# Layer 3's distance decay: the linear part through four empty rows of the head strips, the diagonal blocks by identity products, the tables made on GpSimd

## The chip, the cores and the metric

The kernel runs on one core of a Trainium2 chip. The metric is the device time of one execution in microseconds; the times shown are those of three runs. One more execution was taken with the hardware profiler, and all rows come from it.

## The reference

Four layers work in turn on x, four sequences (lanes) of 256 tokens and 128 features. Each layer has a cross attention on ctx with 16 heads of 8 features, and then a layer of 8 experts with a router; both are added to x behind a tanh gate. The score term differs by layer: in layers 0 and 1 a mask, in layer 2 a window of 4 positions, in layer 3 a decay with the distance of the two positions:

```python
scores = jnp.einsum('bhqd,bhkd->bhqk', Q, K) / jnp.sqrt(jnp.float32(Dk))
pos = jnp.arange(S, dtype=jnp.float32)
decay = -time_decay * jnp.abs(pos[:, None] - pos[None, :])
scores = scores + decay[None, None, :, :]
attn = jax.nn.softmax(scores, axis=-1)
```

The experts of layers 0, 1 and 3 have 512 hidden units (relu, gelu, relu), those of layer 2 are gated ones of 128 hidden units with a ninth, shared expert.

## The kernel before

**Staging.** There are 16 phases, layer times lane (n = 4 x layer + lane). A slot of the outer loop runs the attention of phase a = slot beside the experts of phase f = slot - 2, in ten steps s = 0 to 9; prev = slot - 1 and nxt = slot + 1 are finished and begun in it. So slots 12 to 15 hold layer 3's attention; slots 12 and 13 run beside layer 2's gated experts, slots 14 and 15 beside layer 3's own. In slots 0 and 1 there are no experts yet. Every engine has its own queue, in an order written out by hand, and semaphores between them.

**One attention phase.** Queries and keys are projected, each split in a high and a low part in the rounded type fp32r, and spread on strips of 32 rows, one head each (spread_q, spread_k), where rows 0 to 23 hold three products of the parts. Rows 24 and 25 of the key strips are ones (ones_rows, added in copy_k_stack, line 976); against them stand the negative row maximum's high and low parts. Rows 26 to 31 are zero. In steps 0 to 7 TensorE makes the scores of two heads, queries on partitions, for the maximum (max_scores, line 526, bank smax); VectorE adds the mask or table and takes row maxima (reduce_max, line 1008), and every second step splits four heads' maxima into max_parts (split_max, line 1025: lines 1032 and 1034). TensorE turns them (turn_max, line 546), VectorE adds them to q_stack, which gives qm_stack (add_max, line 1037). Two steps later exp_scores (line 557) makes the scores again, keys on partitions: first the bias by score_bias (line 248) into the bank sexp, by a product of the identity with a table, and on it the product of k_stack and qm_stack. ScalarE takes the exponential (line 816) and TensorE multiplies by v (times_v). In step 8 kv_project(nxt) waits for all four qm_stack of the phase.

**Layer 3's table.** score_bias issues for each head two identity products of 512 columns, one with decay_hi and one with decay_lo; that is four a step and 128 in all. reduce_max adds decay, in full precision.

**Making the tables.** GpSimd makes the integer distances (line 446). VectorE makes band, decay, decay_hi and decay_lo in make_decay (line 984), in slot 0 at step 7, ahead of add_max of step 8. dist and dist_neg lie in the hidden tile of the experts, so ScalarE's first hidden units (line 847) wait for decay_made, as exp_scores does from layer 2 on.

**GpSimd's queue.** Before the loop constants and lane 0's masks; in slot 0 the other lanes' masks, scalings (L454, L460), at step 5 rstd of the next phase's norm (lines 407 and 410), at step 6 x_res (line 421). In slots 1 to 4 at step 2 the masks of layer 1, at step 5 rstd(an), at step 6 x_res and rstd(fn). VectorE's normalise (line 943) takes them at steps 6 and 7. In step 9 ScalarE writes normed_hi (copy_turned_high, line 791).

Of the kernel before, what the change touches and what calls it, by code (L numbers as in the profile page):

```python
# [81 lines left out]
def flamingo_layers(nc, ins, out):  # L82
    ctx = ExitStack()
    with ctx:
# [6 lines left out]
        def sem(name):  # L91
# [37 lines left out]
        decay_hi = sb("decay_hi", [P, TT, S], F32R)  # L129
        decay_lo = sb("decay_lo", [P, TT, S], F32R)  # L130
# [29 lines left out]
        dist, dist_neg = hidden[:, 0, TT:2 * TT, :], hidden[:, 1, 0:TT, :]  # L160
        pre_act = sb("pre_act", [P, 2, 2, S])
# [39 lines left out]
            sem("iota_made"), sem("dist_made"), sem("decay_made"), sem("tanh_made"), sem("v_set"))  # L201

# [45 lines left out]
        def score_bias(eng_mm, bank, lane, layer):  # L248

            if layer == 3:  # L250
                eng_mm(bank, ident_r[:, :], decay_hi[:, :, :].rearrange("p t n -> p (t n)"), start=True, stop=False,
                       skip_group_check=True)
                eng_mm(bank, ident_r[:, :], decay_lo[:, :, :].rearrange("p t n -> p (t n)"), start=False, stop=False,
                       skip_group_check=True)
# [71 lines left out]
        with nc.Block(no_gpsimd_drain=True) as block:  # L326
# [64 lines left out]
            def _(pool):  # L391
# [20 lines left out]

                def residual_with_bias(n):
# [32 lines left out]
                pool.iota(iota_i, [[P, TT], [-1, S]], base=0, channel_multiplier=1).then_inc(iota_made, 1)  # L446
                for slot in range(PHASES + LAG):
                    a, f, nxt, prev = phases(slot)
                    for s in range(SLOT_STEPS):
# [19 lines left out]
                        if s == 6 and prev is not None:  # L469
                            rstd(fn, prev)  # L470


            @block.tensor
            def _(pe):
# [71 lines left out]
                def turn_max(n, g):  # L546
                    pe.wait_ge(ident_made, 3)
                    pe.wait_ge(max_lo, GROUPS * n + g + 1)
                    if filling(n) and GROUPS * n + g:
                        pe.wait_ge(qm_ready, GROUPS * n + g)  # L550
# [6 lines left out]
                def exp_scores(n, s):  # L557
                    layer, b = n // LANES, n % LANES
                    pe.wait_ge(ident_made, 4)
                    if layer < 2:  # L560
                        pe.wait_ge(mask_made, masks_for(n))
                    else:
                        pe.wait_ge(decay_made, TT + 3)
# [207 lines left out]
            def _(act):  # L771
# [19 lines left out]
                def copy_turned_high(n):  # L791
                    if n // LANES != 2:
                        act.wait_ge(fn.turned, n + 1)
                        act.activation(normed_hi[:, :], hbank[:, 1, 0:S], ACT.Copy).then_inc(turned_hi, 1)
# [44 lines left out]
                def hidden_units(n, e):  # L839
                    layer, done = n // LANES, experts_before(n) + e  # L840
                    for u in range(2):
                        act.wait_ge(up_psum, 2 * done + u + 1)
                        if layer == 0:
                            if done >= 2:
                                act.wait_ge(y_psum, done - 1)
                            elif u == 0:
                                act.wait_ge(decay_made, TT + 3)
# [81 lines left out]
            def _(dve):  # L929
# [46 lines left out]
                def copy_k_stack(n):  # L976
                    dve.wait_ge(k_spread, n + 1)
                    if n >= 2:
                        dve.wait_ge(exp_psum, STEPS * (n - 1))
                    dve.tensor_scalar(k_stack[:, n % 2, :, :].rearrange("p g n -> p (g n)"),  # L980
# [3 lines left out]
                def make_decay():  # L984

                    dve.wait_ge(iota_made, 1)
                    dve.tensor_copy(dist, iota_i).then_inc(dist_made, 1)
                    dve.wait_ge(dist_made, 1)
                    dve.tensor_scalar(dist_neg, dist, -1.0, None, ALU.mult).then_inc(dist_made, 1)
                    dve.wait_ge(dist_made, 2)  # L990
                    dve.tensor_tensor(dist, dist, dist_neg, ALU.max).then_inc(dist_made, 1)
                    dve.wait_ge(dist_made, 3)
                    for t in range(TT):
                        lo, n = window(2, t)
                        dve.tensor_scalar(band[:, t, :], dist[:, t, lo:lo + n], float(WINDOW), -BIG, ALU.is_gt, ALU.mult)\
                           .then_inc(decay_made, 1)
                    dve.wait_ge(w_small, SMALL)
                    dve.tensor_scalar(dist_neg, dist, time_decay[:, 0:1], -1.0, ALU.mult, ALU.mult)\
                       .then_inc(dist_made, 1)
                    dve.wait_ge(dist_made, 4)  # L1000
                    dve.tensor_copy(decay[:, :, :], dist_neg).then_inc(decay_made, 1)
# [357 lines left out]
```

## Time and profile before

| | us |
|---|---|
| median of 3 runs | 879.49 |
| lowest, highest | 875.42, 886.49 |
| the profiled execution | 882.35 |
| its span, first to last instruction | 880.5 |
| mean granted clock of TensorE | 0.953 of full |

In the span there are 18207 instructions. Starts are in microseconds from the span's start; the difference of 1.85 us between the execution and its span lies around it. Durations of TensorE's products overlap, since the next one enters while the last one drains, so the distance of two starts tells what a product takes of the queue. The page's slices are a fortieth of the span, 22 us each.

### The profile page before, as it was taken

Reading aid. Unit: us, or ns where it says so; the run is one execution under the profiler, and the core shown is the slowest. Engines: PE = TensorE matmul, PEld = TensorE weight load, DVE = VectorE, ACT = ScalarE, POOL = GpSimd, SP = SyncE. Lnnn points to the kernel's source line nnn. Section 1 sums busy time; section 2 is a strip of 40 time slices with the busy share of each in tenths; the row PEclk is TensorE's granted clock in tenths of the full one; section 3 lists DMA queues with packets and bytes.
Section 4 is the critical chain, followed back from the end, with each engine's and each line's share of the span. In section 5 each row is a group of like instructions: output and inputs, shape, how many; then the busy total and the mean of one; then the engine's idle time right before and its main releaser. Section 6 shows DMA issues by size and latency. Waiting matters only on the chain.

```text
span 880.5 us, 18207 instructions
## 1 busy us (share of the span) xinstructions
PE 780.0 (89%) x6320; PEld 618.2 (70%) x6320; DVE 601.0 (68%) x2473; ACT 439.6 (50%) x898; POOL 78.7 (9%) x132
## 2 busy tenths in 40 slices
PE   3677999999999898898888888889798999999997
PEld 2343687888878676676777876667565678787987
DVE  4666656666667798895987967878786865554332
ACT  1242435344445697795886852423232344544543
POOL 4702102011000000000010100101010101000000
PEclk9966999999999999998999996999898999999999
DMA  6636000100001130000000000100000000000000
GB/s 161 192 85 187 26 1 13 38 1 1 2 2 48 49 97 1 2 1 2 1 2 1 1 2 25 49 1 2 0 2 1 1 2 1 8 1 2 7 7 8
DMA packets 22153, 22.74 MB, mean 26 GB/s; under 512 B 3104, under 2 KB 15920, under 8 KB 22064
## 3 DMA queue, kind: packets, MB, share of 16 engines
q1 hardware_dynamic: 22064, 21.57, 8.7%
q8 instruction: 53, 0.87, 0.4%
q14 instruction: 36, 0.29, 0.1%
HBM read 21.04 MB, written 0.52 MB: 24 GB/s over the span
## 4 chain that ended last, share of the span: by engine, by line
PE 61%; DVE 18%; ACT 10%; issue 6%; DMA 2%; SPq 2%; POOL 1%; ACTq 0%; DVEq 0%
PE ybank L476 17%; PE hbank L476 15%; PE sexp L476 10%; PE smax L476 10%; PE cbank L476 5%; DVE smax L1021 5%; ACT gelu_t L863 4%; ACT pre_act L863 3%; DVE hidden L1162 3%; DVE acc L1191 2%; DMA up_in<-in_up_w 1%; PE cbank L602 1%; DVE row_max L1021 1%; DVE qm_stack L1041 1%; ACT probs L816 1%
## 5 line engine op out<-in xcount | busy, mean ns | idle before, releaser
L816 ACT ACTIVATE probs<-sexp 128x1024 f32<-128x1024 f32 x96 | 99.0, 1031 | 115.0 <-PE sexp L476 109.3
L476 PE MATMUL ybank<-down_a,hidden 128*128 128x128 f32 x1024 | 129.4, 279 | 1.6 <-DVE acc L1191 1.6
L476 PEld LDWEIGHTS ybank<-down_a,hidden 128*128 128x128 f32 x1024 | 119.2, 192 | 8.1 <-issue 2.3
L476 PE MATMUL hbank<-normed_hi,up_hi 128*128 128x256 f32 x384 | 116.0, 302 | 5.0 <-ACT gelu_t L863 4.2
L1021 DVE CUSTOM_DVE_ANT_0 smax<-smax,mask 128x256 f32<-128x256 f32 x224 | 88.0, 455 | 38.8 <-PE smax L476 31.0
L476 PE MATMUL hbank<-normed_lo,up_hi 128*128 128x256 f32 x384 | 107.2, 279 | 0.0
L476 PE MATMUL hbank<-normed_hi,up_lo 128*128 128x256 f32 x384 | 107.1, 279 | 0.0
L1191 DVE SCALAR_TENSOR_TENSOR acc<-ybank,gate_use,acc 128x128 f32<-128x128 f32 x224 | 67.8, 344 | 43.9 <-PE ybank L476 43.5
L476 PEld LDWEIGHTS hbank<-normed_hi,up_hi 128*128 128x128 f32 x384 | 72.3, 188 | 12.3 <-issue 8.8
L476 PEld LDWEIGHTS sexp<-qm_stack,k_stack 32*128 32x128 f32 x512 | 40.8, 197 | 48.7 <-issue 44.9
L476 PE MATMUL ybank<-down_b,hidden 128*128 128x128 f32 x512 | 66.5, 284 | 7.6 <-issue 7.2
L476 PEld LDWEIGHTS hbank<-normed_lo,up_hi 128*128 128x128 f32 x384 | 72.3, 188 | 0.0
L476 PEld LDWEIGHTS hbank<-normed_hi,up_lo 128*128 128x128 f32 x384 | 72.0, 188 | 0.0
L1021 DVE DVE_READ_ACCUMULATOR2_ANT row_max<- 128x1 f32 x512 | 71.6, 140 | 0.0
L853 ACT ACTIVATE hidden<-hbank,hid_bias 128x256 f32<-128x256 f32 x128 | 50.2, 476 | 41.5 <-PE hbank L476 41.5
L476 PE MATMUL smax<-k_stack,q_stack 32*128 32x256 f32 x480 | 63.5, 341 | 8.3 <-DVE qm_stack L1041 3.7
L476 PEld LDWEIGHTS ybank<-down_b,hidden 128*128 128x128 f32 x512 | 61.6, 197 | 12.2 <-issue 11.1
L476 PE MATMUL sexp<-qm_stack,k_stack 32*128 32x256 f32 x512 | 68.3, 346 | 0.0
L476 PE MATMUL cbank<-probs,v_cols 128*32 128x256 f32 (+1 forms) x1024 | 67.4, 383 | 0.0
L1021 DVE CUSTOM_DVE_ANT_0 smax<-smax,decay 128x256 f32<-128x256 f32 x128 | 50.3, 455 | 23.4 <-PE smax L476 23.2
L863 ACT ACTIVATE pre_act<-hbank,hid_bias 128x256 f32<-128x256 f32 x128 | 54.3, 484 | 19.4 <-DVE hidden L1162 15.3
L848 ACT ACTIVATE hidden<-hbank 128x512 f32<-128x512 f32 x64 | 37.8, 598 | 44.0 <-PE hbank L476 41.0
(177 smaller groups left out, 1446.6 us busy)
## 6 DMA issues: line engine op xcount, KB each, us to landing
up_in<-in_up_w SPq DMA_DIRECT2D x24, 256.0 KB, 2.6
pre_act<-in_mask SPq DMA_DIRECT2D x16, 256.0 KB, 2.9
glu_w<-in_glu_w SPq DMA_DIRECT2D x3, 512.0 KB, 5.2
x<-in_x SPq DMA_DIRECT2D x4, 128.0 KB, 2.3
ctx_t<-in_ctx_t SPq DMA_DIRECT2D x4, 128.0 KB, 2.5
out<-x SPq DMA_DIRECT2D x4, 128.0 KB, 1.8
wk<-in_wk SPq DMA_DIRECT2D x1, 256.0 KB, 3.0
wv<-in_wv SPq DMA_DIRECT2D x1, 256.0 KB, 3.4
```

Of the source, the lines that this page charges most:

```text
L476: return nc.tensor.matmul(o, lhs, rhs, **kw)
L602: last = nc.tensor.transpose(cbank[:, (2 * t + g) * P:(2 * t + g + 1) * P], sums[:, u, first:first + P], ident[:, :])
L816: last = act.activation(probs[:, k % PROBS, :, :, :].rearrange("p j t n -> p (j t n)"), sexp[:, :, :].rearrange("p j n -> p (j n)"), ACT.Exp)
L848: act.activation(hidden[:, done % 2, 2 * u:2 * u + 2, :].rearrange("p c n -> p (c n)"), hbank[:, u, :], ACT.Relu).then_inc(hid_ready, 1)
L853: last = act.activation(hidden[:, done % 2, 2 * u + c, :], hbank[:, u, c * S:(c + 1) * S], ACT.Relu, bias=hid_bias[3][:, e, 2 * u + c:2 * ...
L863: last = act.activation(to[:, u, c, :], hbank[:, u, c * S:(c + 1) * S], func, bias=hid_bias[1][:, e, 2 * u + c:2 * u + c + 1])
L1021: last = dve.tensor_tensor_reduce(scores, scores, bias, 1.0, -3.0e38, ALU.add, ALU.max, row_max[:, 2 * s + j, t:t + 1])
L1041: dve.tensor_tensor(qm_stack[:, g % 2, :], turn_bank(n), q_stack[:, g, :].bitcast(F32), ALU.add)\
L1162: dve.scalar_tensor_tensor(out=hidden[:, done % 2, 2 * u:2 * u + 2, :], in0=gelu_t[:, u, :, :], scalar=1.0, in1=pre_act[:, u, :, :], op0=A ...
L1191: last = dve.scalar_tensor_tensor(out=o, in0=y, scalar=g, in1=o, op0=ALU.mult, op1=ALU.add)
```

## The change

Written without the absolute value, the decay is linear on each side of the diagonal. With queries of tile t and keys of tile u, the two blocks with t and u different lie wholly on one side; the two diagonal blocks need a correction, there called bend: -2 d max(distance, 0) in a block, d being time_decay.

- score_bias: in layer 3 the two identity products of a head read bend_hi and bend_lo, 256 columns instead of 512, and write only blocks 0 and 3 of the four 128-column blocks of the bank.
- The linear part comes in through rows 26 to 29 of the strips: copy_k_stack in layer 3 adds key_rows (128 x 256, for all four groups) instead of ones_rows, as a tensor_tensor; set_token_cols writes token_cols into four columns of max_parts, once, in slot 12 at step 0, and turn_max from phase 12 on waits for it (cols_made). q_stack's rows there stay zero, so max_scores doesn't change; it still uses decay through reduce_max.
- make_decay moves from VectorE (slot 0, step 7) to GpSimd (slot 0, step 6, after x_res): 31 instructions, each waiting for the one before. It waits for mark_rows, two small reductions of VectorE in the old place. It uses normed_hi as scratch, so copy_turned_high waits for decay_made, and so does reduce_max at step 0 in layers 2 and 3. A second iota makes the key positions.

```diff
@@ score_bias
             if layer == 3:
-                eng_mm(bank, ident_r[:, :], decay_hi[:, :, :].rearrange("p t n -> p (t n)"), start=True, stop=False,
-                       skip_group_check=True)
-                eng_mm(bank, ident_r[:, :], decay_lo[:, :, :].rearrange("p t n -> p (t n)"), start=False, stop=False,
-                       skip_group_check=True)
+                near = bank.rearrange("p (b n) -> p b n", n=P)[:, 0:4:3, :]
+                eng_mm(near, ident_r[:, :], bend_hi[:, :, :], start=True, stop=False, skip_group_check=True)
+                eng_mm(near, ident_r[:, :], bend_lo[:, :, :], start=False, stop=False, skip_group_check=True)
@@ gpsimd
+                def make_decay():
+                    steps = [0]
+                    def done(i):
+                        i.then_inc(dist_made, 1)
+                        steps[0] += 1
+                        pool.wait_ge(dist_made, steps[0])
+                    pool.wait_ge(iota_made, 2)
+                    pool.wait_ge(rows_made, 2)
+                    d = time_decay[:, 0:1]
+                    halves = [slice(t * P, (t + 1) * P) for t in range(TT)]
+                    done(pool.tensor_copy(dist, iota_i))
+                    done(pool.tensor_scalar(dist_neg, dist, -1.0, None, ALU.mult))
+                    done(pool.tensor_scalar(token_pos[:, :], dist[:, :, P], d, None, ALU.mult))
+                    for away in (dist, dist_neg):
+                        done(pool.tensor_scalar(away, away, 0.0, None, ALU.max))
+                    for t, away in enumerate((dist, dist_neg)):
+                        done(pool.tensor_scalar(bend[:, halves[t]], away[:, t, halves[t]], -2.0, None, ALU.mult))
+                    done(pool.tensor_scalar(bend, bend, d, None, ALU.mult))
+                    both = bend.rearrange("p (t n) -> p t n", n=P)
+                    done(pool.tensor_copy(bend_hi[:, :, :], both))
+                    done(pool.tensor_tensor(bend_lo[:, :, :], both, bend_hi[:, :, :].bitcast(F32), ALU.subtract))
+                    done(pool.memset(token_cols[:, :, 0:2].bitcast(F32), 1.0))
+                    done(pool.tensor_copy(token_cols[:, :, 2], token_pos[:, :]))
+                    done(pool.tensor_tensor(token_cols[:, :, 3], token_pos[:, :], token_cols[:, :, 2].bitcast(F32),
+                                            ALU.subtract))
+                    done(pool.tensor_tensor(dist, dist, dist_neg, ALU.add))
+                    for t in range(TT):
+                        lo, n = window(2, t)
+                        done(pool.tensor_scalar(band[:, t, :], dist[:, t, lo:lo + n], float(WINDOW), -BIG, ALU.is_gt, ALU.mult))
+                    done(pool.tensor_scalar(dist_neg, dist, d, None, ALU.mult))
+                    done(pool.tensor_scalar(decay[:, :, :], dist_neg, -1.0, None, ALU.mult))
+                    done(pool.tensor_copy(key_rows[:, :], pos_i))
+                    done(pool.tensor_scalar(key_rows[:, :], key_rows[:, :], d, None, ALU.mult))
+                    done(pool.tensor_copy(normed_hi[:, :], key_rows[:, :]))
+                    done(pool.tensor_tensor(bend, key_rows[:, :], normed_hi[:, :].bitcast(F32), ALU.subtract))
+                    done(pool.tensor_scalar(bend, bend, slope_rows[:, 1:2], None, ALU.mult))
+                    done(pool.tensor_scalar(key_rows[:, :], normed_hi[:, :].bitcast(F32), slope_rows[:, 0:1], None, ALU.mult))
+                    done(pool.tensor_tensor(key_rows[:, :], key_rows[:, :], bend, ALU.add))
+                    done(pool.tensor_scalar(key_rows[:, P:S], key_rows[:, P:S], -1.0, None, ALU.mult))
+                    for t, op in enumerate((ALU.subtract, ALU.add)):
+                        done(pool.tensor_tensor(row_consts[:, t:t + 1], ones_rows[:, :], sign_rows[:, :], op))
+                    for t in range(TT):
+                        half = key_rows[:, halves[t]]
+                        done(pool.tensor_tensor(half, half, row_consts[:, t:t + 1].broadcast_to([P, P]), ALU.add))
+                    pool.tensor_copy(token_pos[:, :], row_consts[:, :]).then_inc(decay_made, 1)
...
+                pool.iota(pos_i, [[1, S]], base=-P, channel_multiplier=0).then_inc(iota_made, 1)
...
+                        if slot == 0 and s == 6:
+                            make_decay()
@@ turn_max
+                    if n >= 3 * LANES:
+                        pe.wait_ge(cols_made, TT)
@@ copy_turned_high
+                        act.wait_ge(decay_made, 1)
@@ copy_k_stack
+                    if n // LANES == 3:
+                        dve.wait_ge(decay_made, 1)
+                        dve.tensor_tensor(k_stack[:, n % 2, :, :], smax[:, :, :].rearrange("p a (c n) -> p (a c) n", n=S),
+                                          key_rows[:, :].unsqueeze(1).broadcast_to([P, GROUPS, S]), ALU.add)\
+                           .then_inc(k_ready, 1)
+                        return
@@ vector
-                def make_decay():
...
+                def mark_rows():
+                    by_row = ident[:, :].rearrange("p (h r) -> p r h", r=32)
+                    dve.tensor_reduce(slope_rows[:, :], by_row[:, 3 * DK + 2:3 * DK + 4, :], AX, ALU.add).then_inc(rows_made, 1)
+                    rows = ident[:, :].rearrange("p (h r) -> p h r", r=32)[:, :, 3 * DK + 4:3 * DK + 6]
+                    dve.tensor_reduce(sign_rows[:, :], rows, mybir.AxisListType.XY, ALU.add).then_inc(rows_made, 1)
+                def set_token_cols():
+                    dve.wait_ge(decay_made, 1)
+                    dve.wait_ge(max_turned, GROUPS * 3 * LANES)
+                    for t in range(TT):
+                        dve.tensor_copy(max_parts[:, t, :, 3 * DK + 2:3 * DK + 6],
+                                        token_cols[:, t, :].unsqueeze(1).broadcast_to([P, GH, 4])).then_inc(cols_made, 1)
...
+                        if a == 3 * LANES and s == 0:
+                            set_token_cols()
...
                         if slot == 0 and s == STEPS - 1:
-                            make_decay()
+                            mark_rows()
```

## Rows read from the trace of the kernel before

**Rows 1.** The page's busy line, and the granted clock of TensorE in 40 slices (tenths).
```profile
PE 780.0 (89%) x6320; PEld 618.2 (70%) x6320; DVE 601.0 (68%) x2473; ACT 439.6 (50%) x898; POOL 78.7 (9%) x132
...
PEclk9966999999999999998999996999898999999999
```
**Rows 2.** The page's chain that ended last, share of the span by engine.
```profile
PE 61%; DVE 18%; ACT 10%; issue 6%; DMA 2%; SPq 2%; POOL 1%; ACTq 0%; DVEq 0%
```
**Rows 3.** Busy time by stretch: length, PE, PEld, DVE, ACT, POOL, clock, DMA share, GB/s.
```profile
640.00:692.00 52.00, 47.06 (x321) 32.51 (x319) 39.40 (x171) 17.29 (x28) 4.34 (x10) 0.93 0.00 1
...
735.00:780.00 45.00, 44.39 (x383) 37.14 (x383) 26.77 (x121) 20.58 (x41) 2.71 (x6) 1.00 0.02 4
```
**Rows 4.** Instructions of the tile decay_hi: duration ns min/median/max, first and last start.
```profile
L476 PE MATMUL sexp<-decay_hi,ident_r x64: 388/445/775, 630.5 to 813.3; 128*128 128x512 f32 x64
```
**Rows 5.** TensorE's timeline in slot 15: start, duration, operands.
```profile
783.79 0.28 PE L476 MATMUL hbank<-normed_hi,up_lo 128*128 128x256 f32 x1
...
784.85 0.28 PE L476 MATMUL hbank<-normed_hi,up_lo 128*128 128x256 f32 x1
...
785.86 0.40 PE L476 MATMUL sexp<-decay_lo,ident_r 128*128 128x512 f32 x1
786.10 0.40 PE L476 MATMUL sexp<-decay_hi,ident_r 128*128 128x512 f32 x1
```
**Rows 6.** The chain in order of time, slots 12 and 13: start, length, what.
```profile
630.82 1.89 PE sexp L476 x6
...
687.69 1.36 PE sexp L476 x8
...
693.80 0.18 DVE max_parts L1034
...
694.12 0.41 PE smax L476 x2
```
**Rows 7.** The chain in slots 14 and 15, its first and last score piece.
```profile
727.75 1.25 PE sexp L476 x6
...
812.79 1.60 PE sexp L476 x8
```
**Rows 8.** Timeline of slot 0's end, VectorE and TensorE.
```profile
51.05 0.42 DVE L987 CAST hidden<-hidden 128x512 f32<-128x512 int32 x1
...
52.43 0.42 PE L476 MATMUL ybank<-ident_r,max_parts 128*128 128x128 f32 x2
...
55.04 0.42 DVE L1041 TENSOR_TENSOR qm_stack<-ybank,q_stack 128x256 fp32r<-128x256 f32 x1
55.61 1.19 PE L476 MATMUL smax<-ctx_t,wk 128*128 128x256 f32 x2 [2.76 <-DVE qm_stack L1041]
```
**Rows 9.** GpSimd's groups by form: busy us, mean ns of one, idle before.
```profile
L402 POOL TENSOR_SCALAR mask<-pre_act 128x512 bf16<-128x512 int32 x16 | 31.7, 1983 | 90.8 <-DMA pre_act<-in_mask 45.9 <-PE sexp L476 44.3
...
L421 POOL TENSOR_TENSOR x_res<-x,bo 128x128 f32<-128x128 f32 x24 | 10.5, 462 | 40.4 <-DVE x L1074 40.4
...
L454 POOL TENSOR_SCALAR wq<-wq 128x384 f32<-128x384 f32 x1 | 1.2, 1182 | 0.1
...
L435 POOL TENSOR_SCALAR wq<-wq 128x128 f32<-128x128 f32 x1 | 0.6, 556 | 6.6 <-DMA wq<-in_wq 6.6
```
**Rows 10.** Line 460 on GpSimd, scaled by a pointer: duration ns min/median/max.
```profile
L460 POOL TENSOR_SCALAR bo<-bo,tanh_g x3: 599/626/1059, 35.8 to 37.4; 128x128 f32<-128x128 f32 x3
```
**Rows 11.** Timeline of slot 1: GpSimd's inverse deviation, and VectorE's use.
```profile
83.26 0.23 POOL L407 TENSOR_SCALAR attn_var_eps<-attn_mean_var 128x2 f32<-128x2 f32 x1
83.57 0.72 POOL L410 TENSOR_TENSOR attn_rstd<-attn_var_eps,minus_half 128x2 f32<-128x2 f32 x1
...
88.56 0.59 DVE L943 TENSOR_SCALAR attn_normed<-x,attn_mean_var,attn_rstd 128x128 f32<-128x128 f32 x2
```
**Rows 12.** Line 1034 on VectorE: duration ns min/median/max.
```profile
L1034 DVE SCALAR_TENSOR_TENSOR max_parts<-row_max,max_parts x64: 173/174/528, 26.4 to 806.1; 128x8 fp32r<-128x8 f32 x64
```
**Rows 13.** Line 980 on VectorE, the copy of the key strips.
```profile
L980 DVE TENSOR_SCALAR k_stack<-smax,ones_rows x16: 1282/1283/1286, 17.4 to 761.7; 128x1024 fp32r<-128x1024 f32 x16
```

More of the change, by code:

```diff
@@ L128, in flamingo_layers @@
         decay = sb("decay", [P, TT, S])
-        decay_hi = sb("decay_hi", [P, TT, S], F32R)
-        decay_lo = sb("decay_lo", [P, TT, S], F32R)
+        bend_hi = sb("bend_hi", [P, TT, P], F32R)
+        bend_lo = sb("bend_lo", [P, TT, P], F32R)
+        key_rows = sb("key_rows", [P, S])
+        token_cols = sb("token_cols", [P, TT, 4], F32R)
+        token_pos = sb("token_pos", [P, TT])
+        slope_rows, sign_rows = sb("slope_rows", [P, 2]), sb("sign_rows", [P, 1])
+        row_consts = sb("row_consts", [P, TT])
         band = sb("band", [P, TT, BAND], BF16)
@@ L160, in flamingo_layers @@
         dist, dist_neg = hidden[:, 0, TT:2 * TT, :], hidden[:, 1, 0:TT, :]
+        bend, pos_i = hidden[:, 1, TT, :], hidden[:, 1, TT + 1, :].bitcast(I32)
         pre_act = sb("pre_act", [P, 2, 2, S])
@@ L201, in flamingo_layers @@
             sem("iota_made"), sem("dist_made"), sem("decay_made"), sem("tanh_made"), sem("v_set"))
+        rows_made, cols_made = sem("rows_made"), sem("cols_made")
         class Norm:
@@ L562, in exp_scores @@
                     else:
-                        pe.wait_ge(decay_made, TT + 3)
+                        pe.wait_ge(decay_made, 1)
                     pe.wait_ge(qm_ready, GROUPS * n + s // 2 + 1)
@@ L846, in hidden_units @@
                             elif u == 0:
-                                act.wait_ge(decay_made, TT + 3)
+                                act.wait_ge(decay_made, 1)
                             act.activation(hidden[:, done % 2, 2 * u:2 * u + 2, :].rearrange("p c n -> p (c n)"),
@@ L982, in copy_k_stack @@
                                       ALU.add).then_inc(k_ready, 1)
-                def make_decay():
[L986 to L992, printed above, removed]
-                    for t in range(TT):
[L994 to L1001, printed above, removed]
-                    dve.tensor_copy(decay_hi[:, :, :], dist_neg).then_inc(decay_made, 1)
-                    dve.wait_ge(decay_made, TT + 2)
-                    dve.tensor_tensor(decay_lo[:, :, :], dist_neg, decay_hi[:, :, :].bitcast(F32), ALU.subtract)\
-                       .then_inc(decay_made, 1)
-                    dve.wait_ge(decay_made, TT + 3)
@@ L1008, in reduce_max @@
                 def reduce_max(n, s):
                     layer, b = n // LANES, n % LANES
-                    if layer < 2 and s == 0:
-                        dve.wait_ge(mask_made, masks_for(n))
+                    if s == 0:
+                        dve.wait_ge(*(mask_made, masks_for(n)) if layer < 2 else (decay_made, 1))
                     dve.wait_ge(max_psum, STEPS * n + s + 1)
```

## The prediction

> **What bounds the kernel now.** Read the page's busy line first, for the engine that can bound at all: TensorE is busy 89% of the span, VectorE 68%, GpSimd 9% [rows 1]. That is an average over four layers, so the chain of work that ended last comes next: TensorE has 61% of it, VectorE 18%, ScalarE 10%, GpSimd 1% [rows 2]. A TensorE instruction that goes away helps only where it stands on that chain. The change touches two stretches, the score steps of layer 3 (slots 12 to 15, where a lane's attention runs beside the experts of the two phases before) and the end of slot 0, where the tables are made.
>
> The table by stretch splits layer 3 in two. In slots 14 and 15, beside layer 3's own experts, TensorE is busy 44.39 of 45 us at full clock and VectorE 26.77: nothing but TensorE sets the time there. In slots 12 and 13, beside layer 2's gated experts, TensorE has 47.06 of 52 us and VectorE 39.40: the chain goes to and fro [rows 3]. In order of time it says how. In an even step it runs through the score products (a piece of 1.36 us at 687.69) to the up products; in the odd step after it goes over ScalarE and VectorE to the row maxima, whose last split (L1034, 693.80) releases the turn at 694.12, while the odd step's score products run in VectorE's shadow [rows 6]. From 630.82 to 709.97 the chain holds 10 such score pieces of 16 steps [rows 6]; from 727.75 to 812.79 it holds all 16 of 16 [rows 7].
>
> **The score products, the large term.** Each of layer 3's 32 steps issues four identity products of 512 columns (two heads, decay_hi and decay_lo; 64 of each in all, of which decay_hi's are shown) [rows 4]. The change halves the columns of all four; their number and weight loads stay. What a product costs the queue is the distance between starts, not its duration, since products overlap. Two 512-column ones start at 785.86 and 786.10, 0.235 us apart with a third 0.23 later; ten 256-column products of the same type, each with its own 128x128 weights, start between 783.79 and 784.85, nine distances of 0.118 us [rows 5]. So a product saves 0.117 us and a step 4 x 0.117 = 0.47 us. The weight load does not hold a 256-column product back, as that same run shows. The strided output (blocks 0 and 3 of the bank) I price at nothing; no row has one, so the upper bound is that a product stays at 0.235 and nothing is saved (the last rival).
>
> The Trainium skill, page TensorE: Matmul & The Clock Gate, Part 1, gives the distance of matmuls at full clock as columns over 2.4 GHz and about 2.5 ns. By it a step would save about 0.43 us, an estimate, where the rows give 0.47; the sum goes by the rows.
>
> On the chain: 16 pieces in slots 14 and 15 and 10 in slots 12 and 13 [rows 6, 7], 26 x 0.47 = 12.2 us. The six others stand beside VectorE's chain; TensorE only waits longer for the maxima, so nothing. The first piece of slot 12 takes 1.89 us for six products against 1.36 for eight [rows 6]: half clock, so its columns are worth up to twice as much, +0.4. Against that, in slots 14 and 15 the products also cover VectorE: q_lo and, in six steps, qm_stack, become ready some 0.1 to 0.2 us after a shortened step would need them. I take off 1.0 (from 0 to 2). Term: 12.2 + 0.4 - 1.0 = 11.6 us.
>
> **Tables off VectorE, at the start.** make_decay runs on VectorE from 51.05 until the qm_stack addition behind it in the queue starts at 55.04, for which kv_project of lane 1 waits 2.76 us, until 55.61 [rows 8]. Once the tables are gone the addition waits for the turn of the maxima instead, issued at 52.43 for 0.42 us: it can start at about 52.92, so kv_project at 53.49 with the same 0.57 us from start to start [rows 8]. That gains 2.1 us, not the 4.0 of the tables; the bounds are 0 and 4.0. The two reductions of mark_rows in their place are small ones (0.17 each by the small operation of [rows 12]) and end by 51.5, before the turn.
>
> **Tables on GpSimd.** It waits for mark_rows, so it starts at about 51.6, and issues 31 instructions, each waiting for the one before. Prices: a scaling of 128 columns takes 0.556 us and one of 384 takes 1.182 [rows 9], so 0.24 us and 2.45 ns a column; 512 columns 1.50, 256 columns 0.87; a pointer as the scalar changes little (0.60 at 128) [rows 10]. Two tensors: 0.462 at 128 [rows 9], with the same 0.24 ahead 1.13 at 512 and 0.68 at 256; copies, which have no row of their own that fits, go at this rate. The two-operation mask takes 1.98 at 512 [rows 9], so 0.78 at 160. Then: five scalings of 512 (7.5), four of 256 (3.5), three of 128 (1.7), one tiny (0.2), two bands (1.6), copies and two-tensor ones of 512 twice (2.3), of 256 six times (4.1), of 128 twice (0.9), six tiny (1.3): 23.1 us. Thirty waits of 0.08 each (from the end of 83.26 + 0.23 to 83.57 [rows 11]) add 2.4. So 25.5 us, ending at about 77. Upper bound: all 7,100 columns at the mask's 3.4 ns: 24 + 31 x 0.24 + 2.4 = 34 us, ending at 85.6. A lower time changes nothing, since an earlier end is free.
>
> What is late if it ends late? Behind it on GpSimd stand the two mask instructions of slot 1 (2 x 1.98 us [rows 9]) and the inverse deviation (83.26 to 84.29), which VectorE takes at 88.56, some 86.4 once the start is 2.1 earlier [rows 11]. From the tables' end GpSimd needs those 3.96 and 1.03, some 5.1 us with the waits, so it may end at 81.3. At 77 it costs nothing; at the bound of 85.6 it costs 4.3 us, one for one. ScalarE's new wait in copy_turned_high and layer 0's first hidden units come later than this and are covered if it is.
>
> While GpSimd works, small VectorE operations can be held: L1034 takes 174 ns mostly and up to 528 [rows 12], and GpSimd's scaling of 128 columns up to 1059 [rows 10]. With some 25 more us of GpSimd beside slot 0 and 1 I take 0.5 us off (0 to 2). The Trainium skill, GPSIMD Engine Reference, table of section 1, says that GpSimd shares its SBUF interfaces with VectorE and contends with those of its instructions that use two ports or two SBUF inputs, a rule against this move. The trace agrees in kind by those two maxima.
>
> **What is added in layer 3.** Four key-strip copies become additions; the copy takes 1.283 us for 1024 columns and reads PSUM already [rows 13], the addition of 256 columns from PSUM 0.42 [rows 8], which at a column a ns is the same at 1024: 0 (within 0.1 each). set_token_cols puts two small copies (0.17 each) ahead of slot 12's first maxima, where VectorE is on the chain: -0.35. TensorE's wait for cols_made falls in a turn that waits for later maxima: 0.
>
> **Sum.** 11.6 + 2.1 - 0.5 - 0.35 = 12.9 us. The profiled execution took 882.35 us, 880.5 of it the span; it becomes 869.5. The median shown is 879.49, 2.9 below that execution, and the runs span 11 us. I forecast the median: 879.49 - 12.9 = 866.6.
>
> **Rivals.** (a) *Given back in slots 12 and 13.* VectorE closes the even steps too. For it: it is busy 39.40 of 52 us there [rows 3]. Against: every even piece is followed on the chain by TensorE work. Without the 10 pieces (4.7 and 0.4), gain 7.8: 871.7.
> (b) *GpSimd late, slower than before.* Place: the inverse deviation of slot 1. It costs from an end past 81.3 on, one for one, and decides the sign only past 94.2, when making the tables takes 42.6 us, 1.7 times my sum and 1.25 times its upper bound. At that bound the kernel still gains 8.6: 870.9; at 46 us it would read 883. For it: 31 instructions in series and prices stretched from 128 to 512 columns; against: they are this engine's own.
> (c) *The clock.* The granted clock falls to 0.6 of full in slots 0 and 1, and once in the middle [rows 1]. Moving a 2.8 us hole of TensorE can move where it rises: one of the two slices at 0.6 (80% of its 22 us at half clock) at full clock instead is worth, by TensorE's 61% of the chain [rows 2], 22 x 0.8 x 0.61 / 2 = 5.4 us, 861.2; it can go as far the other way.
> (d) *The products don't get shorter* with half the columns: only the start and the small terms are left, 1.3 us: 878.2.
>
> **Chances.** Forecast (863 to 870) 0.58; (a) 0.14; (b) 0.12, of it 0.04 slower than before; (c) 0.13, mostly downward; (d) 0.03. Likeliest: 866.6. The range takes in (a), (b) at its bound, most of (c), and the 0 to 2 and 0 to 4 of the small terms: 859 to 874. About 2% (17.6 us) is what a measurement of this kernel can tell from no change; below 861.9 lies the better half of (c) and the ends of the small terms, 0.17; above 897 almost nothing, and I leave 0.04 for a GpSimd far off its prices; 0.79 within.
>
> **What would show it.** The identity products at a distance of 0.118 us, score pieces of the chain in slots 14 and 15 of about 0.85 instead of 1.3; slots 14 and 15 shorter by 3.5 us each, 12 and 13 by 2.5 each, with TensorE's wait for L1034 in their odd steps longer by 0.47. kv_project of lane 1 at 53.5 instead of 55.61. GpSimd's last table instruction near 77, and no VectorE wait for attn_rstd in slot 1. The forecast is wrong if products keep their distance, if GpSimd passes 81, or if the clock in the first 100 us differs.

## The result, and the profile after

| | before | changed |
|---|---|---|
| median of 20 executions each, us | 878.06 | 869.87 |
| lowest, highest | 873.75, 888.02 | 865.74, 876.77 |
| the profiled execution | 882.35 | 869.51 |
| its span | 880.5 | 867.8 |
| mean granted clock in it | 0.953 | 0.952 |

The ratio is 0.9936 with a 95% interval of 0.9915 to 0.9957: less time, but by 3.8 to 7.5 us by that interval, about 5.6, and by 8.2 us by the medians, where 12.9 was forecast. The ratio of the medians, 0.9907, lies outside that interval; what sets the two apart is not shown, so both are carried along. The time lies in the forecast's range (859 to 874); the gain is less than half of the forecast by the ratio and under two thirds by the medians. The two profiled executions, at the same mean clock, differ by 12.7 us in the span. That is the first hint that part of what is missing lies in the clock.

The page of the changed kernel, its busy line, the granted clock in 40 slices and the chain by engine, as in [rows 1, 2]:

```profile
PE 761.7 (88%) x6290; PEld 615.0 (71%) x6320; DVE 597.8 (69%) x2468; ACT 439.1 (51%) x898; POOL 100.7 (12%) x164
...
PEclk9976999999999999998999998967899999999999
...
PE 61%; DVE 16%; ACT 10%; issue 8%; DMA 2%; SPq 2%; POOL 1%; ACTq 0%; DVEq 0%
```

TensorE's share of the chain has not moved, VectorE's fell by two points. Now by slot, by the table of busy times in stretches (length, PE, PEld, DVE, ACT, POOL, clock, DMA share, GB/s). A stretch runs from one q_stack copy of ScalarE to the next, so it is one slot. Kernel before, slots 12, 13, 14 and all from 15 on:

```profile
616.56:664.80 48.24, 42.98 (x290) 30.57 (x293) 36.69 (x156) 15.88 (x27) 2.71 (x6) 0.93 0.00 1
664.80:712.95 48.15, 43.26 (x290) 30.29 (x293) 36.91 (x157) 16.14 (x27) 2.71 (x6) 0.93 0.01 1
712.95:765.10 52.15, 51.54 (x442) 43.23 (x443) 29.60 (x133) 25.29 (x51) 2.71 (x6) 1.00 0.00 1
765.10:880.50 115.40, 107.44 (x930) 96.03 (x928) 45.76 (x202) 51.71 (x120) 2.74 (x6) 1.00 0.02 6
```

Changed kernel, the same:

```profile
614.10:660.55 46.45, 39.77 (x290) 29.76 (x293) 36.67 (x158) 15.94 (x26) 2.71 (x6) 0.93 0.00 1
660.55:706.73 46.18, 39.49 (x290) 29.11 (x293) 36.85 (x157) 16.23 (x27) 2.69 (x6) 0.93 0.01 1
706.73:755.73 49.00, 48.21 (x442) 42.42 (x442) 29.56 (x133) 25.27 (x52) 2.70 (x6) 1.00 0.00 1
755.73:867.80 112.07, 104.15 (x930) 95.31 (x928) 45.87 (x202) 51.63 (x120) 2.73 (x6) 0.99 0.02 6
```

Slots 14 and 15 are 3.15 and 3.33 us shorter, slots 12 and 13 1.79 and 1.97: 10.2 us. The identity products have the shape of the change (compare [rows 4]), and so have the pieces of the chain, 0.80 to 1.14 in slots 14 and 15 where they were 1.25 to 1.60. First the tile bend_hi (duration min/median/max, first and last start), then TensorE's timeline in slot 13, where the second, third and fourth start 0.12 us apart:

```profile
L534 PE MATMUL sexp<-bend_hi,ident_r x64: 277/332/562, 628.0 to 800.8; 128*128 128x256 f32 x64
```

```profile
682.71 0.28 PE L534 MATMUL sexp<-bend_lo,ident_r 128*128 128x256 f32 x1
682.83 0.28 PE L534 MATMUL sexp<-bend_hi,ident_r 128*128 128x256 f32 x1
682.95 0.28 PE L534 MATMUL sexp<-bend_lo,ident_r 128*128 128x256 f32 x1
```

Now two pieces of the chain in slot 13 and the wait behind the second, and then the same turn in the timeline of the kernel before:

```profile
682.75 0.91 PE sexp L534 x7
...
686.79 0.90 PE sexp L534 x8
687.70 0.98 issue
688.68 0.41 PE smax L534 x2
```

```profile
694.12 0.41 PE L476 MATMUL smax<-ident_r,max_parts 128*128 128x128 f32 x2 [0.57 <-DVE max_parts L1034]
```

Both steps' pieces stand on the chain now, because the profile lays the wait ahead of the turn to the issue and not to VectorE. The wait of 0.98 us is the same one that took 0.57 us before; it is longer by 0.41, about the 0.47 that a step of products is shorter.

The end of slot 0, timeline of the changed kernel, for [rows 8]: TensorE's turn, VectorE's addition, kv_project.

```profile
51.67 0.42 PE L534 MATMUL ybank<-ident_r,max_parts 128*128 128x128 f32 x2
...
52.13 0.43 DVE L1098 TENSOR_TENSOR qm_stack<-ybank,q_stack 128x256 fp32r<-128x256 f32 x1 [1.25 <-PE ybank L534]
...
52.70 0.67 PE L534 MATMUL smax<-ctx_t,wk 128*128 128x256 f32 x2 [0.61 <-DVE qm_stack L1098]
```

kv_project starts at 52.70 instead of 55.61. The wait is now for the turn, as forecast; it also runs at full clock (0.67 us for two products that took 1.19).

GpSimd and its user, for [rows 9, 11]:

```profile
51.01 0.61 POOL L432 CAST hidden<-hidden 128x512 f32<-128x512 int32 x1 [11.40 <-DVE sign_rows L1056]
...
75.26 0.18 POOL L466 COPY token_pos<-row_consts 128x2 f32<-128x2 f32 x1
...
79.97 0.72 POOL L416 TENSOR_TENSOR attn_rstd<-attn_var_eps,minus_half 128x2 f32<-128x2 f32 x1
```

```profile
84.04 0.59 DVE L1004 TENSOR_SCALAR attn_normed<-x,attn_mean_var,attn_rstd 128x128 f32<-128x128 f32 x2
```

The tables take 24.4 us (25.5 by the forecast), and VectorE takes the inverse deviation 3.3 us after it is ready, with no wait.

So on this pair of profiles every term can be seen, the columns at 10.2 us for 11.6. What differs between executions is the clock. Of the changed kernel's 20 runs, 11 lie from 865.7 to 870.3 and 9 from 873.2 to 876.8, and mean clock and time go together: 866.67 at 0.964, 876.49 at 0.949. In the profile before, slots 10 and 11 took 49.7 and 41.6 us, in the changed one 44.4 and 48.9, though the change reaches neither slot: each kernel had one long stretch at half clock, the lower of the granted clock's two levels (20.5 and 23.9 us), in different slots. Before, then changed:

```profile
525.31:575.00 49.69, 43.57 (x294) 31.79 (x296) 38.62 (x166) 18.53 (x43) 2.70 (x6) 0.79 0.12 33
575.00:616.56 41.56, 35.93 (x290) 26.79 (x292) 33.59 (x157) 13.79 (x34) 2.69 (x6) 0.96 0.01 2
```

```profile
520.73:565.18 44.45, 37.65 (x294) 27.83 (x296) 38.10 (x166) 18.41 (x42) 2.70 (x6) 0.92 0.13 37
565.18:614.10 48.92, 44.52 (x290) 32.66 (x293) 33.92 (x157) 13.88 (x34) 2.69 (x6) 0.76 0.00 1
```

### The profile page after: what moved, and what is told of

Its sections match the earlier page's. It is cut to its first block, busy times and chain, and to the rows that moved or that the text cites. A ratio compares the mean times of both kernels' runs of the same rounds, so it can differ in the third digit from the quotient of the medians.

```text
span 867.8 us, 18220 instructions
## 1 busy us (share of the span) xinstructions
PE 761.7 (88%) x6290; PEld 615.0 (71%) x6320; DVE 597.8 (69%) x2468; ACT 439.1 (51%) x898; POOL 100.7 (12%) x164
## 4 chain that ended last, share of the span: by engine, by line
PE 61%; DVE 16%; ACT 10%; issue 8%; DMA 2%; SPq 2%; POOL 1%; ACTq 0%; DVEq 0%
PE ybank L534 18%; PE hbank L534 16%; PE smax L534 10%; PE sexp L534 9%; PE cbank L534 6%; DVE smax L1078 4%; ACT gelu_t L924 4%; ACT pre_act L924 3%; DVE hidden L1219 3%; DVE acc L1248 2%; PE cbank L662 1%; DMA up_in<-in_up_w 1%; DVE row_max L1078 1%; DVE qm_stack L1098 1%; ACT probs L877 1%
## 5 line engine op out<-in xcount | busy, mean ns | idle before, releaser
L534 PEld LDWEIGHTS hbank<-normed_hi,up_hi 128*128 128x128 f32 x384 | 72.5, 189 | 12.1 <-issue 8.7
L413 POOL TENSOR_SCALAR attn_var_eps<-attn_mean_var 128x2 f32<-128x2 f32 x16 | 3.6, 223 | 508.7 <-DVE attn_mean_var L997 508.5
```

Of the source, the lines that this page charges most:

```text
L413: pool.tensor_scalar(ln.var_eps[:, :], ln.mean_var[:, :, 1], EPS, None, ALU.add)\
L534: return nc.tensor.matmul(o, lhs, rhs, **kw)
```

## The experiments

Theory A: the terms are about right, and part of the gain is handed back as time at half clock. Theory B: the terms themselves are about half as large, most of the products' shortening being hidden. Each kernel was timed in 6 to 12 executions; four executions of 984 to 2349 us (two of the kernel before, one of e2, one of e4) are left out of everything below but the medians and ratios. "Half clock" below is worked out for each execution from its time and mean clock, 2 x (1 - clock) x time. A straight line through all executions of all kernels, each kernel with its own offset, says that 1 us at half clock costs 0.31 us (0.02), with 1.6 us of scatter left. That offset is what I call "at equal half clock", with a 95% interval in brackets. The straight line is an average over places, and in some the price is higher: slot 11 takes 40.0 us wholly at full clock (e6) and 48.9 with 23.5 us at half clock (changed), 0.38 us for each.

| kernel | median us | its before | half clock, mean us | against before at equal half clock |
|---|---|---|---|---|
| before (90 executions) | | 878.1 to 882.1 | 72.7 (2.5) | 0 |
| changed (32, e1 among them) | 869.9, 870.3 | 878.06, 879.06 | 79.1 (3.5) | -11.0 (0.6) |
| e2 columns only | 872.5 | 879.06 | 82.3 (3.4) | -10.7 (1.0) |
| e3 tables on GpSimd only | 874.7 | 879.06 | 66.3 (4.9) | -2.6 (1.0) |
| e4 changed, 512 columns | 877.5 | 879.06 | 68.6 (8.4) | -0.7 (1.0) |
| e7 columns in slots 14, 15 | 875.5 | 880.29 | 75.2 (6.1) | -6.4 (1.0) |
| e8 columns in slots 12, 13 | 878.9 | 880.29 | 82.4 (5.8) | -3.6 (1.0) |

**e1, the changed kernel again.** No edit.

> The changed kernel once more, so that its profile and its times can be set beside those of the experiments. Theory A (the terms were right, and what is missing is time at half clock): layer 3's four slots again some 10 us shorter than before's, lane 1's kv_project again near 53, and the executions fall into two groups some 5 us apart, the upper one at the lower mean clock. Theory B (the terms themselves are too large): a gain of 5 to 6 us in every group, at equal clock.

870.31 against 879.06, ratio 0.9897 (0.9857 to 0.9936), 8.75 us. In its profile slot 13 took 52.1 us, 20.5 of it at half clock, six more than the same slot in the other profile; slots 14 and 15 are 48.9 and 112.1, the same to 0.1. Its kv_project of lane 1 starts at 53.65. The executions spread from 864.8 to 875.0 and do not form the two groups that were expected. Neither theory is shut out by the total alone, but at equal half clock the gain is 11.0, which speaks for A. The table by stretch, slots 12 and 13:

```profile
612.65:657.89 45.24, 38.21 (x290) 28.46 (x294) 36.72 (x158) 15.86 (x27) 2.71 (x6) 0.96 0.00 1
657.89:709.97 52.08, 46.21 (x290) 33.76 (x293) 37.08 (x157) 16.35 (x28) 2.70 (x6) 0.80 0.01 1
```

The same work, the same program, 6.8 us apart, and VectorE busy the same 37 us in both: only TensorE's clock differs, 0.96 and 0.80.

**e2, the columns alone.** The kernel before with

```diff
-                eng_mm(bank, ident_r[:, :], decay_hi[:, :, :].rearrange("p t n -> p (t n)"), ...
-                eng_mm(bank, ident_r[:, :], decay_lo[:, :, :].rearrange("p t n -> p (t n)"), ...
+                near = bank.rearrange("p (b n) -> p b n", n=P)[:, 0:4:3, :]
+                for part, first in ((decay_hi, True), (decay_lo, False)):
+                    blocks = part[:, :, :].rearrange("p t (u n) -> p (t u) n", n=P)[:, 0:4:3, :]
+                    eng_mm(near, ident_r[:, :], blocks, start=first, stop=False, skip_group_check=True)
```

> The kernel before, with its identity products of layer 3 cut to blocks 0 and 3 of the bank (256 columns of decay_hi and decay_lo); nothing else is changed, so the decay of the two off-diagonal blocks is left out of the exponentials. Theory A: the column term alone, 11 to 12 us less than before. Theory B (the shadow of the row maxima hides most of it): 5 to 6 us. If the columns cost nothing: 0.

872.54, ratio 0.9934 (0.9897 to 0.9970), 6.5 us by the medians: between the theories in the raw time, A's at equal half clock (10.7). Its mean time at half clock, 82.3 us, is the longest of e1 to e4.

**e3, the tables alone.** make_decay of before, on GpSimd's queue behind x_res of slot 0, the maximum of distance and its negative made by two maxima with 0 and a sum.

> The kernel before, with make_decay moved to GpSimd (the old tables, in 11 instructions after x_res of slot 0); products, strips and copies are those of before. Theory A: 2.1 us less than before, kv_project of lane 1 near 53.5. If the earlier start is lost again to the clock or to transfers: 0. If VectorE beside GpSimd suffers: slower by 1 or more.

874.66, ratio 0.9970 (0.9932 to 1.0008), 4.4 by the medians, 2.6 (1.0) at equal half clock; by the ratio alone it can't be told from nothing. kv_project starts at 53.28. Over all profiles it starts at 52.5 to 53.7 in the nine with the tables on GpSimd (mean 53.0) and at 54.1 to 56.4 in the eight without (mean 55.4). The copy of lane 1's q_stack stands at 60.4 to 61.9 in the nine and at 62.6 to 66.5 in the eight, 4.1 us apart in the mean; the earliest of the eight is e6.

**e4, the changed kernel with 512 columns.**

```diff
-        bend_hi = sb("bend_hi", [P, TT, P], F32R)
+        bend_hi = sb("bend_hi", [P, 2 * TT, P], F32R)
...
-                eng_mm(near, ident_r[:, :], bend_hi[:, :, :], start=True, stop=False, skip_group_check=True)
+                eng_mm(bank, ident_r[:, :], bend_hi[:, :, :].rearrange("p b n -> p (b n)"), start=True, stop=False,
+                       skip_group_check=True)
```

and the same for bend_lo, blocks 1 and 2 being zeroed on GpSimd.

> The changed kernel with its four identity products a step back at 512 columns (bend tables padded with zeros over blocks 1 and 2); all else stays changed. Theory A: 11 to 12 us slower than the changed kernel, so about 1.5 to 2 us faster than before. Theory B: 5 us slower than the changed kernel.

877.51, ratio 0.9981 (0.9938 to 1.0024): 7.4 us slower than the changed kernel by the medians, between the two theories, and 10.3 at equal half clock, since the changed kernel spent 79 us at half clock and e4 69. Its slots 14 and 15 last 52.1 and 115.5, those of before. Undoing the columns takes back what e2 gained.

**e5 and e6, the clock held.** TensorE stands idle at the head of slots 10 to 13: in step 1 the turn of the maxima waits for split_max, which on VectorE stands behind the router's chain. The changed kernel, slot 12, TensorE's timeline (the row before the hole and the row after it), and the granted clock in stretches of 4 us:

```profile
619.44 0.60 PE L662 MATMUL cbank<-ident,sums 128*128 128x128 f32 x4
623.70 0.52 PE L534 MATMUL smax<-ident_r,max_parts 128*128 128x128 f32 x2 [3.66 <-issue]
```

```profile
618.00:622.00 4.00, 1.58 (x12) 1.21 (x12) 3.62 (x24) 0.61 (x2) 0.00 (x0) 1.00 0.00 0
622.00:626.00 4.00, 2.30 (x8) 1.51 (x8) 3.35 (x16) 0.38 (x1) 0.00 (x0) 0.73 0.01 2
626.00:630.00 4.00, 4.00 (x20) 3.33 (x19) 2.58 (x12) 0.42 (x2) 0.00 (x0) 0.50 0.00 0
```

The clock falls just behind the hole. The experiments fill it with products that compute nothing:

```diff
                             if turn_next and layer == 2:
+                                if s == 1:
+                                    for _ in range(24):
+                                        mm(sexp[:, 0, 0:S], ident_r[:, :], bend_hi[:, :, :].rearrange("p t n -> p (t n)"),
+                                           start=True, stop=True, skip_group_check=True)
                                 turn_max(a, s // 2)
```

In e6, the kernel before, the moving operand is decay_hi[:, 0, :]. The bank sexp is free there.

> The changed kernel with 24 extra identity products of 256 columns (24 x 0.118 = 2.8 us at full clock, into a bank that is free then, result unused) in front of the first turn of the maxima in slots 10 to 13, where TensorE stands idle for 3.3 to 3.7 us. Theory A (part of the gain goes to time at half clock that begins in this hole): in slots 10 to 13 nearly no half clock is left, the mean clock rises by 0.02 or more, and the kernel is 8 us or more faster than the changed one, 860 to 862, and its runs scatter less. Theory B (the hole does not set the clock): the same mean clock, and 0 to 2 us slower.

> The kernel before with the same 24 extra products in slots 10 to 13. Theory A: mean clock up as well, some 871 to 873; its distance to the changed kernel with the same products is then the change's own worth with the clock held, 10.5 to 13 us, more than the 8 to 9 seen without them. Theory B: the distance stays 8 to 9 us.

e5 has 855.82, ratio 0.9729 (0.9688 to 0.9769) to before; e6 868.12, ratio 0.9878 (0.9840 to 0.9915). Work that computes nothing makes the kernel before 12 us faster and the changed one 14, both more than was expected (871 to 873 for e6, 860 to 862 for e5). Between e5 and e6 stand 12.3 us. Part of that is clock still: e6's executions spent 45.6 us at half clock, those of e5 and e9 40.6. At equal half clock the distance is 9.6 us (some 1.6). The chip ran slots 11 to 13 wholly at full clock; e6, then e5, slots 12 and 13:

```profile
601.81:647.36 45.55, 43.16 (x314) 31.47 (x317) 36.46 (x156) 15.84 (x27) 2.70 (x6) 1.00 0.01 1
647.36:693.17 45.81, 43.78 (x314) 31.45 (x317) 36.75 (x157) 16.12 (x27) 2.70 (x6) 1.00 0.00 1
```

```profile
607.41:651.07 43.66, 39.53 (x314) 30.35 (x316) 36.50 (x158) 15.86 (x27) 2.71 (x6) 1.00 0.01 2
...
651.07:695.04 43.97, 40.17 (x314) 30.35 (x316) 36.68 (x157) 16.24 (x27) 2.71 (x6) 1.00 0.00 1
```

With the clock out of it the columns are worth 1.89 and 1.84 us in these two slots. The filled hole itself, e5 in slot 12:

```profile
613.10 3.12 PE L534 MATMUL sexp<-bend_hi,ident_r 128*128 128x256 f32 x24
617.00 0.41 PE L534 MATMUL smax<-ident_r,max_parts 128*128 128x128 f32 x2 [0.79 <-issue]
```

The turn still waits 0.79 us for its maxima, so here the 24 products delay nothing.

**e7 and e8, the columns by place.** e2's edit under `lane >= 2` (slots 14, 15) and under `lane < 2` (slots 12, 13).

> The kernel before with 256 columns in the identity products of slots 14 and 15 alone (the off-diagonal decay of lanes 2 and 3 is left out). Both stretches are at full clock anyway. Theory A: 6.5 us less than before, at the same time at half clock. Theory B: 3 us.

> The kernel before with 256 columns in slots 12 and 13 alone (lanes 0 and 1). Theory A: 3.8 us less at equal time at half clock, but more half clock than before, so that 0 to 3 us are left in the times. Theory B (no part for the clock): 3.8 to 4.7 us less in the times as well.

e7: 875.52, ratio 0.9935 (0.9900 to 0.9971), 4.8 us by the medians and 6.4 (1.0) at equal half clock. e8: 878.87, ratio 0.9985 (0.9949 to 1.0022), 1.4 us, not to be told from nothing; at equal half clock 3.6 (1.0), with 82.4 us at half clock against 72.7. The sum of the two, 10.0, is e2's 10.7 within the intervals. The forecast's own terms there were 6.5 for e7 and 5.1 for e8.

**e9 and e10, GpSimd late.** e9 is e5 once more; e10 repeats the second table instruction:

```diff
-                    done(pool.tensor_scalar(dist_neg, dist, -1.0, None, ALU.mult))
+                    for _ in range(11):
+                        done(pool.tensor_scalar(dist_neg, dist, -1.0, None, ALU.mult))
```

> The changed kernel with the 24 extra products in slots 10 to 13 once more, as the base of this group. Theory A: 854 to 858 at a mean clock of 0.97 to 0.98. Theory B: back at the changed kernel's 870.

> That base, with one 512-column scaling of GpSimd's tables done eleven times instead of once: 10 x 1.6 = 16 us more, so that the tables end at about 91.4 instead of 75.4 and slot 1's inverse deviation at 96.7, where VectorE takes it at 84.0. If the tables are hidden only while they end by about 79 to 81, one for one after: 12 to 13 us slower than the base. If GpSimd's work is hidden anyway (other waits cover it): 0 to 3 us.

e9 857.63 (ratio 0.9728, 0.9675 to 0.9782), e10 869.68 (0.9881, 0.9826 to 0.9937): 12.1 us for 16 us more on GpSimd, where 16 less the 3.3 us of slack is 12.7. VectorE's timeline in slot 1 of e10, the row of [rows 11] with its wait:

```profile
96.89 0.88 DVE L1009 TENSOR_SCALAR attn_normed<-x,attn_mean_var,attn_rstd 128x128 f32<-128x128 f32 x2 [12.55 <-POOL attn_rstd L416]
```

So the place and the price of rival (b) are right, one for one; the changed kernel stays 3.3 us clear of it.

**e11 and e12, the two halves with the hole filled.** e3 and e2, each with the 24 products in slots 10 to 13.

> The kernel before with its old tables on GpSimd and with the 24 extra products: the start term with the clock of slots 10 to 13 held. Against the kernel before with the extra products (868.1): 2.1 us less by the forecast's step; 4.5 us less if TensorE also comes to full clock earlier once the wait behind the tables is gone, as the profiles of slot 0 have it.

> The kernel before with 256-column products over blocks 0 and 3 (the off-diagonal decay is left out of the exponentials) and the 24 extra products: the column term with the clock held. Theory A: 10 to 11 us less than the kernel before with the extra products, so 857 to 858, and with the start term the sum is the 12 us between the two kernels that have the extra products.

e11 866.22 (ratio 0.9814, 0.9765 to 0.9863), 1.9 us less than e6: nearer to the forecast's 2.1 than to 4.5. e12 857.12 (0.9724, 0.9677 to 0.9771), 11.0 less than e6. Sum 12.9, where the whole change gives 12.3 (e5) and 10.5 (e9), with some 2 us of uncertainty on each of these differences. e11 and e12 spent 41.0 and 40.3 us at half clock against e6's 45.6; at equal half clock they are only 0.4 and 8.8 us less than e6. So the columns are confirmed, but the start's gain can't be told from nothing here, and rests on e3 and on the start of kv_project.

**e13 to e15, slots 12 and 13 only.** The fill under `slot >= 3 * LANES`, on before (e13), on e8 (e14) and on the changed kernel (e15).

> The kernel before with the 24 extra products only in slots 12 and 13. Theory A: the half clock of those two slots goes (some 4 to 7 us of time less than before), 873 to 876; slots 10 and 11 keep their scatter.

> That kernel with 256-column products in slots 12 and 13 alone (the off-diagonal decay of lanes 0 and 1 is left out). Without extra products this cut gave 0 to 1.4 us in the times. If what it lost was half clock in those same slots, it now gives its full 3.7 us against the kernel before with the same extra products. If the loss lies elsewhere (slots 10, 11 or later), again 0 to 1.5 us.

> The changed kernel with the 24 extra products only in slots 12 and 13. If the half clock that the change adds lies there: 11 to 13 us less than the kernel before with the same, about 863. If it lies in slots 10 and 11 by chance of where they fall: 8 to 9 us less.

e13 872.41 (0.9960, 0.9936 to 0.9984), e14 869.73 (0.9933, 0.9909 to 0.9957), e15 863.77 (0.9855, 0.9820 to 0.9891). e13 is a little under the 873 to 876 that was expected. e14 is 2.7 us less than e13, where the same cut without the fill showed 1.4, and where full clock would give 3.7: in between, so the added half clock is at most in part in slots 12 and 13 by this test. e14 spent 61.8 us at half clock and e13 57.5, though in both profiles slots 12 and 13 are wholly at full clock. e15 is 8.6 less than e13, the lower of the two expectations, and its six runs scatter from 859.6 to 867.3. This group did not settle the place.

The eight profiles without a fill say more. Time at half clock in each, us:

| kernels | slots 10 and 11 | slots 12 and 13 |
|---|---|---|
| 256 columns in slots 12, 13 (changed, e1, e2, e8) | 30.7, 17.1, 30.7, 30.7 | 13.7, 23.9, 13.7, 13.7 |
| 512 columns there (before, e3, e4, e7) | 23.9, 13.7, 27.3, 20.5 | 13.7, 6.8, 10.2, 6.8 |

The means differ by 6.0 us in slots 10 and 11 and by 6.8 in slots 12 and 13. Up to slot 12 e2, e7 and e8 run the very instructions of the kernel before, so the shorter products can't be the cause of the first difference. With one profile a kernel it may be chance, and then so may the second.

## Why the prediction was wrong

**The columns.** A product's distance was right (0.12 us for the forecast's 0.118): a step on the chain is 0.47 us shorter (a pair of steps in slot 12 takes 8.34 us in e5 and 8.83 in e6 between turns), and hiding most of the odd steps' products behind VectorE was right too. The term was 11.6 and measures 10.0 to 10.7: slots 14 and 15 give 6.5 (16 pieces less 1.0, as in the sum), slots 12 and 13 3.7 at full clock instead of 4.7. That is worth four steps a slot and not the five that the chain held; and the bonus of 0.4 for a piece at half clock does not show. The prediction's list of signs (3.5 and 2.5 us a slot) was above its own sum; the profiles show 3.2 to 3.3 and 1.8 to 2.0.

**The start.** 2.1 us forecast, 1.9 (e11) and 2.6 (e3) measured, by the mechanism named, the addition waiting for the turn. With the fill and at equal half clock it can't be seen (0.4, e11). The profiles show more, 4.1 us by lane 1's q_stack, part of it because kv_project itself runs at full clock in all nine; the totals do not keep it.

**GpSimd.** Right in its price (24.4 for 25.5 us), nearly in the deadline (81.3 by the forecast; 75.44 + 3.35 = 78.8 by the profile) and in its cost, one for one. The key-strip additions take 1.224 us where the copies take 1.283: nothing, as said.

**What failed** is this step of the sum: "26 x 0.47 = 12.2 us", with its corrections 11.6, taken as a gain at the clock of before. It is wrong in two ways. The columns measure 10.0 to 10.7 us, 0.9 to 1.6 less. And the sum has no term for time at half clock: the clock was priced as an accident of equal size on both sides, in rival (c), and only for slots 0 and 1. The changed kernel's executions spent 79.1 us at half clock and those of before 72.7, 6.4 us more (4.3), which at 0.31 us each costs 2.0 us (2.4 at the 0.38 of slot 11). By means over the executions the changed kernel takes 870.8 us and the one before 879.8, 9.0 less; with the 2.0 given back it is the 11.0 at equal half clock, of 12.9 forecast. The medians gave 8.2 and 8.75. The stated ratio, 0.9936, lies lower still, at 5.6; the second measurement has 0.9897, and the two intervals just overlap. What the first ratio has less than 9 us stays open.

Whether the shorter products cause the added half clock is not shown. For it: kernels with 256 columns in slots 12 and 13 and no fill (the changed one, e2 and e8, 55 executions) spent 80.5 us at half clock, those with 512 (before, e3, e4, e7, 125 executions) 72.0, 8.5 us more (3.3) over the whole kernel, and all three of the one kind lie above all four of the other. Against it: in the profiles about half of the difference stands in slots 10 and 11, ahead of the first shortened product, and in e14 it is there though slots 12 and 13 are filled. What is shown is that the holes matter: with them filled in slots 10 to 13, time at half clock falls from 79 to 41 us in the changed kernel and from 73 to 46 in the one before. Every one of slots 10 to 13 has 3.4 us or more at half clock in each of the eight profiles without a fill; slots 11 to 13 have none in the six with all four filled. The Trainium skill, page TensorE: Matmul & The Clock Gate, Part 1, says that the half rate is the default which activity lifts, and that where its changes fall differs from run to run. The traces agree: the clock falls behind a hole of 3.7 us (0.73 and 0.50 in the stretches above), and slot 13 of one program took 46.2 us in one execution and 52.1 in another.

## What to carry to other kernels

Time saved on TensorE beside an engine that closes every second step becomes idle time in those steps (a wait of 0.98 us for 0.57), so count only the other steps. Where executions of one kernel scatter by their clock (865.7 to 876.8 us here), compare kernels at equal time at half clock, and with more than one profile each, before a difference of a few microseconds is put down to the change. Where TensorE has holes of several microseconds between dense work, look at the clock's row behind each; a few products without use in such a hole can be worth more than the change under study (12 and 14 us here; the turn behind still waited 0.79 us). Work moved to an idle engine was free here up to its first consumer's time (3.3 us of slack) and cost one for one after it (12.1 us for 12.7), so count what stands behind it in that queue.

## What the runs showed of the hardware

- 24 products that compute nothing took 12 us off the kernel before (ratio 0.9878) and brought the changed one to 0.9729 of before, the lowest median here. I had not expected the idle head of four slots to cost so much.
- Two slots of the same work in one execution (e1, slots 12 and 13) lasted 45.2 and 52.1 us with the other engines about equally busy, at a clock of 0.96 and 0.80; 1 us at half clock cost 0.31 us of the total on average and 0.38 in slot 11. TensorE's 61% of the chain would give 0.61 / 2 = 0.31, an estimate.
- GpSimd's copies are much cheaper than its arithmetic: 0.61 us for 512 columns from int32 and 0.40 for 256, where a scaling of 512 takes 1.50 and a sum of two tensors 1.28.
